# Setup of an attention and feed-forward block ordered anew: transfers by need, semaphores by group

## The diff under test

The transfers of the setup are issued in another order and count on five semaphores instead of one: c and squares; modulation weights; norm parameters; a middle group (key scale, first attention's weights, selection matrices); a late group (rotation tables, b2, b1, q and k scales). x of the first image and the raw W1 come right behind the norm parameters. The first two of the six modulation column groups are stored to DRAM by themselves, and the rest later. VectorE normalises the first x before the rest of the modulation rows. TensorE transposes it before the bias product and the means. Casts, masks and key bias move from VectorE to ScalarE; the scaling of the rotation tables and the sum into b1 move to POOL, with a copy of the product in a new tile. The loads of the first layer's weights come behind the late group. One unused mask tile goes. The loop body is the same.

```diff
@@ -318,47 +326,48 @@
 
         @block.sync
         def _(e):
-            def c(dst, src, thin=False):
-
-                e.dma_start(dst, src, allow_slow_non_contiguous=thin).then_inc(s_const, 16)
-                N_CONST[0] += 16
-
-            c(silu[:, 0, :], c_in)
-            c(square[:, :, :], square_in)
-            c(wmod, wmod_in.rearrange("(k p) n -> p k n", p=P))
-            c(setup_select, select_in)
-            c(wqkv1[:, :, :], wqkv1_in.rearrange("(k p) n -> p k n", p=P))
-            c(wout[:, :, :], wout_in.rearrange("(k p) n -> p k n", p=P))
-            c(x_res[:, 0, :], kscale_in.to_broadcast([P, D]))
+            def c(s, dst, src, thin=False):
+
+                e.dma_start(dst, src, allow_slow_non_contiguous=thin).then_inc(s, 16)
+
+            c(s_first, silu[:, 0, :], c_in)
+            c(s_first, square[:, :, :], square_in)
+            c(s_wmod, wmod, wmod_in.rearrange("(k p) n -> p k n", p=P))
             for l in range(DEPTH):
-                c(rot[:, l, :, :, :], rot_in)
-                c(b2[:, l, :], b2_in[l:l + 1, :].to_broadcast([P, D]))
-                c(lng[:, l, :], lng_in[l].rearrange("(k p) -> p k", p=P), thin=True)
-                c(lnb[:, l, :], lnb_in[l].rearrange("(k p) -> p k", p=P), thin=True)
-                c(x_ffn[:, l, 0:HD2], qs_in[l:l + 1, :].to_broadcast([P, HD2]))
-                c(x_ffn[:, l, HD2:2 * HD2], ks_in[l:l + 1, :].to_broadcast([P, HD2]))
-                for half in range(2):
-                    c(b1[0:HB, l, half, 0:HT - 1],
-                      b1_in[l, half * HID:half * HID + (HT - 1) * HB].rearrange("(m p) -> p m", p=HB), thin=True)
-                    c(b1[0:HREST, l, half, HT - 1:HT],
-                      b1_in[l, half * HID + (HT - 1) * HB:(half + 1) * HID].rearrange("(p m) -> p m", m=1), thin=True)
-
+                c(s_ln, lng[:, l, :], lng_in[l].rearrange("(k p) -> p k", p=P), thin=True)
+                c(s_ln, lnb[:, l, :], lnb_in[l].rearrange("(k p) -> p k", p=P), thin=True)
+            e.dma_start(y[:, :, :], x_in[0].rearrange("(t p) f -> p t f", p=P)).then_inc(s_xn, 16)
             for l, w in enumerate((w1, w1_other)):
-                e.dma_start(w[:, :, :], w1_in[l].rearrange("(k p) n -> p k n", p=P)).then_inc(s_w1raw, 16)
-            e.wait_ge(s_cst_dve, 1)
-            for what in (0, 1, 3):
-                load_layer(e, 0, what)
-            e.wait_ge(s_mod_r, 1)
-            e.dma_start(mod_dram, mod_rows[:, :]).then_inc(s_mod_st, 16)
+                e.dma_start(w[:, :, :], w1_in[l].rearrange("(k p) n -> p k n", p=P)).then_inc(s_w1raw[l], 16)
+            e.wait_ge(s_mod_a, 1)
+            e.dma_start(mod_dram[:, 0:2 * D], mod_rows[:, 0:2 * D]).then_inc(s_mod_st, 16)
+            c(s_mid, x_res[:, 0, :], kscale_in.to_broadcast([P, D]))
+            c(s_mid, wqkv1[:, :, :], wqkv1_in.rearrange("(k p) n -> p k n", p=P))
             e.wait_ge(s_mod_st, 16)
-
-            e.dma_start(y[:, :, :], x_in[0].rearrange("(t p) f -> p t f", p=P)).then_inc(s_xn, 16)
             for n in range(2):
                 e.dma_start(mod_col[:, n, :], mod_dram[0, n * D:(n + 1) * D].rearrange("(k p) -> p k", p=P),
                             allow_slow_non_contiguous=True).then_inc(s_modc, 16)
+            c(s_mid, setup_select, select_in)
+            c(s_mid, wout[:, :, :], wout_in.rearrange("(k p) n -> p k n", p=P))
+            for l in range(DEPTH):
+                c(s_late, rot[:, l, :, :, :], rot_in)
+                c(s_late, b2[:, l, :], b2_in[l:l + 1, :].to_broadcast([P, D]))
+                c(s_late, x_ffn[:, l, 0:HD2], qs_in[l:l + 1, :].to_broadcast([P, HD2]))
+                c(s_late, x_ffn[:, l, HD2:2 * HD2], ks_in[l:l + 1, :].to_broadcast([P, HD2]))
+            for l in range(DEPTH):
+                for half in range(2):
+                    c(s_late, b1[0:HB, l, half, 0:HT - 1],
+                      b1_in[l, half * HID:half * HID + (HT - 1) * HB].rearrange("(m p) -> p m", p=HB), thin=True)
+                    c(s_late, b1[0:HREST, l, half, HT - 1:HT],
+                      b1_in[l, half * HID + (HT - 1) * HB:(half + 1) * HID].rearrange("(p m) -> p m", m=1), thin=True)
+            e.wait_ge(s_mod_r, 1)
+            e.dma_start(mod_dram[:, 2 * D:6 * D], mod_rows[:, 2 * D:6 * D]).then_inc(s_mod_st, 16)
+            for what in (0, 1, 3):
+                load_layer(e, 0, what)
             e.wait_ge(s_w1n, 2)
             e.dma_start(w1_dram[0], w1[:, :, :].rearrange("p k n -> p (k n)")).then_inc(s_lw[2], 16)
             e.dma_start(w1_dram[1], w1_other.rearrange("p k n -> p (k n)")).then_inc(s_w1st, 16)
+            e.wait_ge(s_mod_st, 32)
             e.wait_ge(s_w1st, 16)
 
             with e.Fori(0, B) as i:
...
+            e.wait_ge(s_first, 32)
             e.wait_ge(s_cst_dve, 3)
             for it in range(NT):
...
+            e.wait_ge(s_mid, 64)
+            e.wait_ge(s_late, 16 * 16)
+            for l in range(DEPTH):
+                ins = e.tensor_tensor(x_ffn[:, l, 0:HD2], x_ffn[:, l, 0:HD2], x_ffn[:, 2, 0:HD2], ALU.mult)
+            ins.then_inc(s_rotp, 1)
+            e.wait_ge(s_rotp, 1)
+            half = HD2 // 2
+            for l in range(DEPTH):
+                for n in range(2):
+                    scale = x_ffn[:, l, n * HD2:(n + 1) * HD2]
+                    e.tensor_tensor(rot[:, l, 2 * n, :, :], rot[:, l, 2 * n, :, :],
+                                    scale.rearrange("p (o d) -> p o d", o=1).to_broadcast([P, NT, HD2]), ALU.mult)
+                    for a in range(2):
+                        dst = rot[:, l, 2 * n + 1, :, a * half:(a + 1) * half]
+                        s = scale[:, (1 - a) * half:(2 - a) * half]
+                        ins = e.tensor_tensor(dst, dst, s.rearrange("p (o d) -> p o d", o=1).to_broadcast([P, NT, half]), ALU.mult)
+            e.wait_ge(s_bc, 1)
+            for rows, ms in ((HB, slice(0, HT - 1)), (HREST, slice(HT - 1, HT))):
+                for l in range(DEPTH):
+                    ins = e.tensor_tensor(b1[0:rows, l, :, ms], b1[0:rows, l, :, ms], b1_shift[0:rows, l, :, ms], ALU.add)
+            ins.then_inc(s_rotp, 1)
             e.wait_ge(s_mod_r, 1)
...
@@ -514,8 +545,16 @@
 
         @block.scalar
         def _(e):
-            e.wait_ge(s_const, N_CONST[0])
+            e.wait_ge(s_first, 32)
             e.activation(silu[:, 1, :], silu[:, 0, :], ACT.Exp, scale=-1.0).then_inc(s_silu_e, 1)
+            e.activation(ident_bf[:, :], ident, ACT.Copy)
+            e.activation(upp_bf[:, :], square[:, 2, :], ACT.Copy)
+            for n in range(4):
+                e.activation(mask_t2[:, n, :], square[:, 1 + n % 2, :], ACT.Copy)
+            e.wait_ge(s_cst_dve, 3)
+            for h in range(H1):
+                e.activation(key_bias[:, h, :], position[:, :], ACT.Copy, scale=-SLOPE[h])
+            e.wait_ge(s_mid, 64)
             for a in range(P // 32):
...
@@ -682,48 +720,55 @@
             e.wait_ge(s_silu, chain[0])
             e.tensor_tensor(silu[:, 1, :], silu[:, 0, :], silu[:, 2, :], ALU.mult).then_inc(s_silu, setup_step())
             e.wait_ge(s_silu, chain[0])
-            e.wait_ge(s_cst_dve, 4)
-            e.tensor_copy(select[:, :, :], setup_select)
-            e.wait_ge(s_cst_dve, 3)
-            for h in range(H1):
-                e.tensor_scalar(key_bias[:, h, :], position[:, :], -SLOPE[h], None, ALU.mult)
-            e.tensor_copy(ident_bf[:, :], ident)
-            e.tensor_copy(low_bf[:, :], square[:, 1, :])
-            e.tensor_copy(upp_bf[:, :], square[:, 2, :])
-            for n in range(4):
-                e.tensor_copy(mask_t2[:, n, :], square[:, 1 + n % 2, :])
-
-            e.tensor_tensor(wqkv1[:, :, D:2 * D], wqkv1[:, :, D:2 * D],
-                            x_res[:, 0:1, :].to_broadcast([P, KD, D]), ALU.mult).then_inc(s_silu, setup_step())
-            e.wait_ge(s_silu, chain[0])
-
+            e.wait_ge(s_silu_t, 1)
+            e.tensor_copy(silu_t[:, :, :], bank[0][:, 0:KD * B].rearrange("p (k b) -> p k b", k=KD)).then_inc(s_silu_c, 1)
+
+            e.wait_ge(s_cst_dve, 2)
+            e.wait_ge(s_ln, 64)
             for l in range(DEPTH):
                 for k in range(KD):
                     ins = e.tensor_scalar(gain_mean[:, l, k, :], ones[:, :], lng[:, l, k:k + 1], 1.0 / D, ALU.mult, ALU.mult)
             ins.then_inc(s_gain, 1)
 
...
+            def copy_mod(n):
+
+                e.wait_ge(s_mod, n + 1)
+                e.tensor_copy(mod_rows[:, 512 * n:512 * n + 512], bank[1 + n][0:B, :]).then_inc(s_mod_c, 1)
+                e.wait_ge(s_mod_c, n + 1)
+
+            def one_more(n):
+
+                return e.tensor_scalar(mod_rows[:, n * D:(n + 1) * D], mod_rows[:, n * D:(n + 1) * D], 1.0, None, ALU.add)
+
+            copy_mod(0)
+            one_more(1).then_inc(s_mod_a, 1)
+
+            e.memset(wait_word[:, :], 0.0).then_inc(s_x3, 1)
+            e.wait_ge(s_x3, 1)
+            e.memset(wait_word[:, :], 0.0).then_inc(s_gx, 1)
+            e.wait_ge(s_gx, 1)
```

(134 more changed lines are left out.)

## The computation

```python
mod = (silu(c) @ wmod).reshape(8, 6, 1, 256)              # c: 8 x 256, wmod: 256 x 1536
sa, ca, ga, sb, cb, gb = (mod[:, n] for n in range(6))
ga = (2 * (ga >= 0) - 1) * maximum(abs(ga), 0.25)         # gb likewise
h = layernorm(x) * (1 + ca) + sa                          # x: 8 x 512 x 256
x = x + ga * attention(h, W_qkv, W_out)                   # 16 heads, ALiBi, causal
h = layernorm(x) * (1 + cb) + sb
x = x + gb * ffn(h)                                       # two layers
# a layer: local attention with rotated, l2-normed q and k (q_scale, k_scale), then
#   h = layernorm(shift(x)) * ln_g + ln_b;  a, g = split(h @ w1 + b1);  x = x + (a * gelu(g)) @ w2 + b2
```

## Baseline

| what | value |
|---|---|
| median of three | 2487.84 us (2484.22 to 2497.74) |
| profiled execution | 2491.63 us, its span 2489.5 us |
| mean granted clock of TensorE | 0.965 |
| busy over the span | PE 2212.2 us (89%), DVE 1567.2 (63%), ACT 999.0 (40%), POOL 734.8 (30%) |
| from 0 to 40 us | PE 4.38 us busy, ACT 6.29, DVE 10.08, POOL 4.07 |
| granted clock from 40 to 80 us, by 10 us | 0.82, 0.50, 0.83, 0.68 |
| first transfers | c 8 KB, squares 512 KB, modulation weights 1536 KB, x of an image 512 KB, each raw W1 1364 KB |
| transfers up to 120 us | 15.07 MB, mean 126 GB/s |

### Profiler output for the unedited kernel

The page is one execution under the profiler, slowest core; times in us unless marked ns, Lnnn a source line. Parts: engine busy times, 40 slices in busy tenths (PEclk is TensorE's granted clock), DMA queues, the critical chain, the costliest instruction groups (busy, mean ns, idle before and its releaser), DMA issues.

```text
span 2489.5 us, 39876 instructions
## 1 busy us (share of the span) xinstructions
PE 2212.2 (89%) x13038; PEld 1391.6 (56%) x13038; DVE 1567.2 (63%) x4632; ACT 999.0 (40%) x3500; POOL 734.8 (30%) x629
## 2 busy tenths in 40 slices
PE   4888999889998989989998898988999889998998
PEld 2445565465644656456564566645565465644656
DVE  3457675676556675575754767558665576656765
ACT  1343434434254252542434433444434434254342
POOL 1124223233323242232422424224232232232332
PEclk8899999999999999989999999999999999999999
DMA  5101111001100012001020011100101001110011
GB/s 180 63 1 35 60 39 40 2 34 60 52 27 26 32 38 77 2 26 43 26 78 1 26 43 43 61 1 27 64 22 61 1 35 60 41 38 24 16 55 60
DMA packets 54518, 100.70 MB, mean 40 GB/s; under 512 B 11318, under 2 KB 45064, under 8 KB 51984
## 3 DMA queue, kind: packets, MB, share of 16 engines
q1 hardware_dynamic: 54288, 97.84, 11.7%
HBM read 90.79 MB, written 7.04 MB: 39 GB/s over the span
## 4 chain that ended last, share of the span: by engine, by line
issue 53%; PE 18%; POOL 15%; DVE 10%; ACT 2%; SPq 1%; POOLq 0%; DMA 0%; DVEq 0%
POOL rnorm L425 7%; PE bank L1362 4%; DVE scratch L938 4%; PE bank L1330 3%; PE bank L1375 2%; PE bank L1344 2%; POOL diag L435 2%; POOL scratch L435 2%; PE bank L1318 2%; ACT scratch L612 2%; POOL x_ffn L506 2%; PE bank L1323 1%; POOL rstd L425 1%; PE bank L1267 1%; POOL scratch L431 1%
## 5 line engine op out<-in xcount | busy, mean ns | idle before, releaser
L425 POOL TENSOR_TENSOR rnorm<-ssq,half_power 128x8 f32<-128x8 f32 x128 | 211.4, 1652 | 468.4 <-ACT scratch L592 468.4
L817 DVE CUSTOM_DVE_ANT_0 scratch<-bank,near 128x512 f32<-128x512 f32 (+3 forms) x512 | 227.1, 486 | 140.2 <-issue 140.2
L569 ACT ACTIVATE scratch<-bank,key_bias 128x256 f32<-128x256 f32 (+3 forms) x512 | 240.0, 524 | 166.9 <-PE bank L1159 160.3
L435 POOL TENSOR_TENSOR diag<-square,neg_max 128x512 bf16<-128x512 f32 x192 | 195.6, 1039 | 366.4 <-DVE neg_max L928 214.2
L938 DVE RECIPROCAL scratch<-bank 128x512 f32<-128x512 f32 (+1 forms) x80 | 217.1, 2714 | 123.1 <-PE bank L1362 122.9
L1255 PE MATMUL bank<-wqkv,hT 128*128 128x512 f32 x512 | 245.2, 624 | 28.6 <-POOL hT L431 22.6
L592 ACT ACTIVATE scratch<-bank 128x64 f32<-128x64 f32 x1024 | 212.6, 250 | 58.1 <-DVE scratch L892 57.9
L612 ACT ACTIVATE scratch<-bank 128x512 f32<-128x512 f32 (+1 forms) x256 | 125.8, 546 | 254.8 <-PE bank L1330 254.7
L1448 PE MATMUL bank<-stack,w_high 128*114 128x512 f32 (+1 forms) x768 | 226.8, 411 | 0.0
L592 ACT ACTIVATION_READ_ACCUMULATOR scratch<-bank 128x1 f32 x1024 | 209.6, 237 | 0.0
L928 DVE CUSTOM_DVE_ANT_0 stack<-bank,square 128x256 fp32r<-128x256 f32 (+1 forms) x512 | 168.8, 386 | 42.1 <-issue 41.4
(11 more groups left out here) (189 smaller groups left out, 4272.1 us busy)
## 6 DMA issues: line engine op xcount, KB each, us to landing
wqkv<-in_L_ffn_wqkv_dram SPq DMA_DIRECT2D x17, 1536.0 KB, 6.5
w<-w_scratch SPq DMA_DIRECT2D x16, 1364.0 KB, 6.2
w<-in_L_ffn_w_dram SPq DMA_DIRECT2D x17, 570.0 KB
wo<-in_L_ffn_wo_dram SPq DMA_DIRECT2D x17, 512.0 KB, 4.0
y<-in_L_attn_x_dram SPq DMA_DIRECT2D x9, 512.0 KB, 4.8
mod_row<-mod_scratch SPq DMA_DIRECT2D x8, 512.0 KB, 4.9
x_res<-in_L_attn_x_dram SPq DMA_DIRECT2D x8, 512.0 KB, 4.0
out_dram<-x_res SPq DMA_DIRECT2D x8, 512.0 KB, 4.1
```

Of the source, the lines that this page charges most:

```text
L425: return e.tensor_tensor(dst, src, half_power[:, 0:width], ALU.pow)
L435: return e.tensor_tensor(dst.rearrange("p (t c) -> p t c", t=NT), square[:, 0:1, :].to_broadcast([P, NT, P]), values.rearrange("p (t o) -> ...
L569: e.activation(probs1[:, kt % 2, 2 * pair + a, 0:w], bank[((2, 3), (4, 7))[unit % 2][a]][:, 0:w], ACT.Exp, scale=SLOPE[h], bias=key_bias[: ...
L817: e.tensor_tensor_reduce(masked1[:, 2 * (it % 2) + a, 0:w], bank[score_bank(g, pair, it) + a][:, 0:w], near[:, NEAR[it]:NEAR[it + 1]], -1. ...
```

## Timing with the edit

The kernel now needs 1.2% less time.

The changed kernel takes 2458.26 us (median of four, 2454.39 to 2462.71) against 2490.52 us before (median of four): a ratio of 0.9876, interval 0.9852 to 0.9901, 1.2% faster. The profiled execution has a span of 2457.1 us, 32.4 us less than before. TensorE enters the loop at 49.80 us instead of 81.11, 31.3 us earlier; what follows takes 2407.3 us instead of 2408.4 (span less loop start). So nearly the whole gain lies ahead of the loop; the remaining 1.1 us are less than this part of the span moves between profiles of kernels with the same loop (2406 to 2412 us).

What follows compares the result with a forecast made beforehand. The prediction took one serial setup chain as the bound, then TensorE: 20 + 15.4 + 12 + 3.7, about 51 us, for the loop's start, 30 us earlier. It expected 2458 us, range 2450 to 2468.

Steps and rivals of the forecast that it cites:

- Only the stretch ahead of the loop changes: Setup before the loop over eight images, which TensorE enters at 81.11 us: the change acts only there; loop body unchanged.
- The modulation product starts near 8.5 us: Setup: waiting only for c, squares and modulation weights, the product starts near 8.5 us instead of 36, taking 7 us again.
- The 7.2 us of table work on VectorE vanish from the chain: Between transposes (28.51) and modulation product (35.97): 7.2 us of VectorE table work moves behind the product or to other engines.
- TensorE is then the limit: Setup: TensorE's transposes by about 20 us, bias product 15.4, means 12, second W1's scaling 3.7; loop starts 30 us earlier.
- Transposes and features ahead of the W1 work: End of setup: transposes and features, 77.6 to 81.1 us before the change, now lie before the W1 work.
- the prediction's sum: Setup: 20 + 15.4 + 12 + 3.7, about 51 us, for the loop's start.
- The rival: the W1 store lands too late for the first maxima: Queue filled by late loads; W1 store over 30 us later against the loop's start: about 2495 us; slower 0.02.

## Looking back

### Why the prediction was right

**Main cause.** The changed kernel is 1.2% faster (2458.26 against 2490.52 us) because TensorE enters the loop at 49.80 us instead of 81.11, and 20.25 of these 31.3 us are the first wait: before, no engine began its work on loaded data until the last of all constants had landed at 25.09 us; now SiLU begins at 4.84 us, when c and the squares are in. Two runs show that, with the work in its new order, this start of the loop needs the new order of the transfers and the separate semaphores together. With the new order, but all computing engines held until everything issued up front had landed, SiLU began at 18.86 us, the loop at 65.36, and the kernel took 2477.95 us. With the separate semaphores, but the transfers in their old order, SiLU and the modulation product began as early as in the changed kernel, and still the loop began at 88.28 us and the kernel took 2497.07 us, 0.3% more than before, because x landed at 47.8 us and TensorE idled 35.3 us. Both runs keep the moved and reordered work of the change, so they do not show what order and semaphores would bring without it. In particular the second run does not show that separate semaphores are worth nothing under the old order of work, where the bias product does not stand behind x.

Point by point:

- *Only the stretch ahead of the loop changes.* Right: the rest of the span is 2407.3 us against 2408.4.
- *The modulation product starts near 8.5 us.* Right: 8.80 us, 0.14 us after its weights landed.
- *The 7.2 us of table work on VectorE vanish from the chain.* Right in the sum: the stretch from SiLU to the product fell by 6.92 us. But moving the tables to other engines is the smaller part of it: with casts and key bias back ahead of the product it began only 1.3 us later, and the rotation scaling, back on VectorE behind the bias product, delayed nothing.
- *TensorE is then the limit: 20 us to the transposes' end, then bias product (W1 with the norm's bias) 15.4, means (W1 with the gain columns) 12, scaling of the second W1 3.7, about 51 us.* Right, 49.80. The bias product followed the transposes at 18.6 instead of 20, took 16.30 instead of 15.4, the means 10.85 instead of 12, the scaling with its waits 4.06 instead of 3.7. That the sum fits to 1.3 us is partly luck: the errors point both ways, and bias product and means together took 27.2 to 30.5 us in kernels with the same products, by how long the low clock lasted. With most of the bias product left out the loop began at 37.05 us and the time fell by 12.4 us against a repeat of the changed kernel, which a limit by late transfers or GpSimd would not allow.
- *Transposes and features ahead of the W1 work.* Right: from the end of the means to the loop it is 4.06 us instead of 10.88. Transposes and features are 3.5 us of that (77.60 to 81.11 before). The other 3.3 us come from scaling the first W1 beside the second means, which the prediction's sum holds by counting 3.7 us for the second W1 alone: VectorE began it at 41.28 us, while TensorE worked on the second.
- *The rival: the W1 store lands too late for the first maxima.* It did not happen. SyncE waited 7.2 us for that store before and after; it had landed by 57.5 us, 9 us before the first maxima, which began at 66.6 us instead of 98.5.
- *The separate store of the first modulation columns* was no term of the sum, and none is shown: with all modulation rows stored at once the features were ready 17 us ahead of their use.

The runs differ by some microseconds where the changed pieces have no part: the loop's share of the span lay between 2406 and 2412 us over the profiles, and the repeat of the changed kernel took 2463.16 us with its loop start at 49.92. Pieces of 1 to 2 us are therefore read from the loop's start, not from the time.

### What to carry to other kernels

In a setup with many loads, find for each engine's first work the one transfer that it needs, issue the transfers in the order of these needs, and give each group its own semaphore; with the work in its new order, the loop's start kept 15.75 of the 31.3 us when the engines waited for all early transfers at once, and nothing when the transfers stayed in their old order. Small scattered loads (here the columns of b1) and weights that are needed late belong behind the last transfer on the chain, or a short store and a needed load queue behind them. Then the chain of the slowest engine is what is left: here 16.3 us of single-column products.

### What the runs showed of the hardware

TensorE's granted clock fell during the bias product, though its records fill the time without a gap, and rose only in the means. Windows of the changed kernel (busy us and count of PE, PEld, DVE, ACT, POOL; granted clock; DMA share; GB/s):

```profile
20.00:24.00 4.00, 4.00 (x27) 4.00 (x26) 3.62 (x12) 1.60 (x4) 0.00 (x0) 0.60 0.93 275
24.00:28.00 4.00, 4.00 (x23) 4.00 (x23) 0.33 (x2) 3.87 (x8) 0.00 (x0) 0.50 0.69 211
28.00:32.00 4.00, 4.00 (x22) 4.00 (x23) 0.00 (x0) 1.97 (x3) 0.00 (x0) 0.50 0.38 11
32.00:36.00 4.00, 4.00 (x18) 3.48 (x19) 0.93 (x4) 0.00 (x0) 3.78 (x8) 0.50 0.92 332
36.00:38.00 2.00, 2.00 (x4) 0.87 (x3) 0.65 (x2) 0.00 (x0) 2.00 (x5) 0.54 1.00 370
38.00:42.00 4.00, 4.00 (x12) 2.04 (x11) 0.72 (x2) 0.00 (x0) 4.00 (x11) 1.00 0.57 160
```

0.50 is the level of 1.2 GHz, 1.00 that of 2.4. Read from two-microsecond windows, with one change of level in a window, the low stretch lasted about 17.1 us in the kernel before, in the changed kernel and in its repeat, 20.5 us with the modulation rows stored at once, 20.5 us with the engines held until all early transfers had landed, and 23.9 us with the tables back on VectorE; bias product and means together took 27.3, 27.2, 27.2, 28.8, 28.8 and 30.5 us. So these 3 us between kernels with the same products go with the length of the low stretch. Why it differs was not settled by these runs.

The clock's record at the start can't be taken as it stands: it shows 1.00 from 0 us on, yet the weight loads of the changed kernel's modulation product came 0.85 us apart up to 13.88 us and 0.43 us apart from 14.34 us on:

```profile
13.02 0.13 PEld L1081 LDWEIGHTS bank<-scratch,silu_t 128*8 128x8 f32 x1 [0.72 <-issue]
13.88 0.12 PEld L1081 LDWEIGHTS bank<-scratch,silu_t 128*8 128x8 f32 x1 [0.72 <-issue]
14.34 0.09 PEld L1081 LDWEIGHTS bank<-scratch,silu_t 128*8 128x8 f32 x1 [0.34 <-issue]
14.77 0.09 PEld L1081 LDWEIGHTS bank<-scratch,silu_t 128*8 128x8 f32 x1 [0.34 <-issue]
```
